# Query's second part in three passes instead of five, and the shared weights' remainders on GpSimd, in a transformer block

**Trace summary.** One profiled execution on the slowest core, in us unless ns is written; L12 is line 12 of the kernel. 1 busy time (PEld: TensorE's weight loads), 2 busy tenths in 40 slices (PEclk: granted clock), 3 DMA queues, 4 the chain that ended last, 5 costly groups with the idle time before them and its releaser, 6 DMA issues.

```text
span 652.4 us, 17464 instructions
## 1 busy us (share of the span) xinstructions
PE 639.1 (98%) x4877; PEld 618.1 (95%) x4878; DVE 505.6 (77%) x1553; ACT 377.5 (58%) x893; POOL 223.6 (34%) x326
## 2 busy tenths in 40 slices
PE   7999999999999999999999999999999999999997
PEld 7999999999999888889999999999999999999997
DVE  2568888888888888767878787878787878787863
ACT  1467676767766676535555555646464646464643
POOL 3233323333243210220343434343434343434340
PEclk9999999999999999999999999999999999999999
DMA  8356444555543333613454454545363635454452
GB/s 238 119 175 191 150 151 146 150 163 167 160 137 120 98 109 80 145 41 79 105 121 108 108 120 94 132 94 128 81 130 78 142 79 130 98 113 115 107 121 54
DMA packets 75044, 79.54 MB, mean 122 GB/s; under 512 B 6489, under 2 KB 66793, under 8 KB 75018
## 3 DMA queue, kind: packets, MB, share of 16 engines
q1 hardware_dynamic: 61498, 64.55, 33.4%
q0 software_dynamic: 11760, 12.31, 12.6%
q10 hardware_dynamic: 1760, 2.39, 1.2%
HBM read 51.91 MB, written 19.32 MB: 109 GB/s over the span
## 4 chain that ended last, share of the span: by engine, by line
PE 87%; DVE 5%; DMA 3%; issue 2%; ACT 1%; POOL 1%; ACTq 0%; DVEq 0%; POOLq 0%; SPq 0%
PE bank L1355 24%; PE bank L1320 12%; PE bank L1372 7%; PE bank L1131 6%; PE bank L1152 5%; PE bank L1212 4%; PE bank L1201 4%; PE bank L1373 3%; PE bank L1182 3%; PE bank L1334 2%; PE bank L1335 2%; PE bank L1336 2%; PE bank L1167 1%; PE bank L1170 1%; DMA base<-c_base 1%
## 5 line engine op out<-in xcount | busy, mean ns | idle before, releaser
L1859 DVE TENSOR_TENSOR s_inter<-s_gate,bank 128x384 f32<-128x384 f32 (+1 forms) x112 | 60.2, 539 | 43.4 <-PE bank L1355 35.0
L1372 PE MATMUL bank<-s_dn,s_in_hi 128*128 128x384 f32 (+1 forms) x287 | 87.6, 367 | 1.0 <-DVE s_in_lo L1867 1.0
L968 ACT ACTIVATE s_gate<-bank 128x384 f32<-128x384 f32 (+1 forms) x112 | 53.3, 477 | 58.1 <-PE bank L1355 58.1
L764 POOL DMA_INDIRECT result<-y_rows,put_idx x40 | 66.5, 1662 | 54.9 <-DVE y_rows L1846 39.3
L1355 PE MATMUL bank<-all_hiA,s_hi 128*128 (+4 forms) x210 | 73.8, 351 | 1.4 <-DVE s_inter L1859 1.3
L1373 PE MATMUL bank<-s_dn,s_in_lo 128*128 128x192 f32 (+1 forms) x287 | 72.1, 251 | 0.0
L1355 PE MATMUL bank<-all_B,s_hi 128*128 (+4 forms) x210 | 70.2, 334 | 0.0
L1355 PE MATMUL bank<-all_B,s_lo 128*128 (+4 forms) x210 | 70.2, 334 | 0.0
L1355 PE MATMUL bank<-all_loA,s_hi 128*128 (+4 forms) x210 | 70.0, 333 | 0.0
L1355 PE MATMUL bank<-all_hiA,s_lo 128*128 (+4 forms) x210 | 69.8, 332 | 0.0
L960 ACT ACTIVATE gate<-bank 116x192 f32<-116x192 f32 x80 | 26.5, 331 | 66.7 <-PE bank L1320 66.4
(11 more groups left out here) (242 smaller groups left out, 2116.7 us busy)
## 6 DMA issues: line engine op xcount, KB each, us to landing
raw_gu<-wgu SPq DMA_DIRECT2D x22, 464.0 KB, 3.7
raw_gu<-wgu SPq DMA_DIRECT2D x44, 232.0 KB, 4.9
patches<-xp SPq DMA_DIRECT2D x14, 588.0 KB, 4.4
down_w<-wdn SPq DMA_DIRECT2D x22, 348.0 KB
result<-s_rows POOLq DMA_DIRECT2D x12, 288.0 KB, 7.0
result<-h SPq DMA_DIRECT2D x16, 192.0 KB
yw_rows<-y SPq DMA_DIRECT2D x16, 192.0 KB
all_hiA<-y_hiA SPq DMA_DIRECT2D x16, 162.5 KB, 2.6
```

Of the source, the lines that this page charges most:

```text
L764: pool.indirect_dma_start(acc[:, :], bass.IndirectOffsetOnAxis(ap=put_idx[:, h:h + 1], axis=0), y_rows[:, h, :], None, compute_op=ALU.add) ...
L968: act.activation(s_gate[m % 2][0:r, 0:width], up_banks(m, alone)[0][0:r, 0:width], ACT.Silu).then_inc(s_gate_ready, 1)
L1372: pe.matmul(bank[0:r, 0:2 * D], s_in_hi[:, m, rows], s_dn[:, m, :], start=m == 0, stop=False)
L1859: dve.tensor_tensor(s_inter[m % 2][0:r, 0:width], s_gate[m % 2][0:r, 0:width], up, ALU.mult).then_inc(s_inter_ready, 1)
```

**Starting point.**

| | before |
|---|---|
| time, median of 3 runs | 655.39 us (654.05 to 657.38) |
| time of the profiled execution | 654.27 us |
| its span | 652.4 us |
| TensorE busy, whole span | 639.1 us (98%) |
| VectorE busy, whole span | 505.6 us (77%) |
| ScalarE busy, whole span | 377.5 us (58%) |
| GpSimd busy, whole span | 223.6 us (34%) |
| mean granted clock of TensorE | 0.997 |

**Computes.**

```python
def _layernorm(x, axis=-1, eps=1e-05):
    m = jnp.mean(x, axis=axis, keepdims=True)
    v = jnp.var(x, axis=axis, keepdims=True)
    return (x - m) / jnp.sqrt(v + eps)

# h: 16 images, each 197 image tokens and 128 text tokens, 192 wide (S = 325)
h = jnp.concatenate([tokens(x), txt], axis=1)
...
# attention, on _layernorm(h)
qkv = x @ W_qkv + b_qkv
q, k, v = jnp.split(qkv, 3, axis=-1)
scores = jnp.einsum('bsd,btd->bst', q, k) / dim_sqrt * M      # M: decay mask, 0.99 ** (i - j), causal
h = h + jnp.einsum('bst,btd->bsd', scores, v)
...
# mixture of experts, on _layernorm(h): 128 experts, best 6, capacity 192, and a shared expert
shared = jax.nn.silu(x @ Wsg) * (x @ Wsu) @ Wsd
h = h + routed + shared
```

**Change tried.** Query's weights are laid side by side in one tile, `qk`: 192 columns of hi, then 64 columns of the second part's lo, then 128 of the first part's lo. One pass with columns 128 to 256 as weights gives hi in rows 0 to 63 of the bank and lo in rows 64 to 127. So the second part takes three matmuls, and its two halves are added: ScalarE copies the lower half to SBUF, VectorE adds the upper one, ScalarE makes the two rounded copies, VectorE the remainder. The remainders of the shared expert's weights (`s_lo`, the lo columns of `s_dn`) are subtracted by GpSimd instead of VectorE, with one small piece (`s_dl`) left on VectorE. On VectorE the order of an image's step is changed, and on TensorE the first of the three score tiles goes ahead of the running counts.

```diff
-        qv_hi = sb("qv_hi", [128, 2, MC + D], F32R)
-        qv_lo = sb("qv_lo", [128, 2, MC + D], F32R)
+        qk = sb("qk", [128, 2, 2 * MC], F32R)
+        v_hi = sb("v_hi", [128, 2, D], F32R)
+        v_lo = sb("v_lo", [128, 2, D], F32R)
...
+        qB_sum = sb("qB_sum", [128, SP])
...
-        qA_ps, qB_ps = psum[7][:, 0:SP], psum[5][0:DB, 0:SP]
+        qA_ps, qB_ps = psum[7][:, 0:SP], psum[5][:, 0:SP]
...
+                def shared_lo(half, i):
+                    pool.wait_ge(s_hi_set, i + 1 + half * PIECES)
+                    cols = bass.ds(i * PIECE, PIECE)
+                    pool.tensor_tensor(s_lo[:, half, cols], raw_s[:, cols], s_hi[:, half, cols].bitcast(F32),
+                                      ALU.subtract).then_inc(s_lo_set, 1)
+
+                def shared_down_lo(i):
+                    pool.wait_ge(sd_hi_set, i + 1)
+                    rows = bass.ds(i * 2, 2)
+                    pool.tensor_tensor(s_dn[:, rows, D:2 * D], raw_sd[:, rows, :], s_dn[:, rows, 0:D].bitcast(F32),
+                                       ALU.subtract).then_inc(sd_lo_set, 1)
+
+                def shared_end_lo():
+                    pool.wait_ge(sd_hi_set, FM // 2 + 1)
+                    pool.tensor_tensor(s_dn[:, FM - 1, D:2 * D], raw_sd[:, FM - 1, :], s_dn[:, FM - 1, 0:D].bitcast(F32),
+                                       ALU.subtract).then_inc(sd_lo_set, 1)
+
+                def step(n, shared=None):
...
+                    if shared is not None:
+                        shared()
...
-                with pool.Fori(2, B - 2) as i:
-                    step(i)
+                with pool.Fori(2, SPLIT_AT[0]) as i:
+                    step(i, lambda: shared_lo(0, i - 2))
+                with pool.Fori(SPLIT_AT[0], SPLIT_AT[1]) as i:
+                    step(i, lambda: shared_down_lo(i - SPLIT_AT[0]))
+                step(SPLIT_AT[1], shared_end_lo)
+                with pool.Fori(SPLIT_AT[1] + 1, B - 2) as i:
+                    step(i, lambda: shared_lo(1, i - (SPLIT_AT[1] + 1)))
...
-                    act.activation(qB_hi[0:DB, :], qB_ps, ACT.Copy)
-                    act.activation(qB_hi[DB:128, :], qB_ps, ACT.Copy).then_inc(q_hi_ready, 1)
+                    act.activation(qB_sum[DB:128, :], qB_ps[DB:128, :], ACT.Copy).then_inc(qB_half, 1)
+                    act.wait_ge(qB_ready, n + 1)
+                    act.activation(qB_hi[0:DB, :], qB_sum[DB:128, :], ACT.Copy)
+                    act.activation(qB_hi[DB:128, :], qB_sum[DB:128, :], ACT.Copy).then_inc(q_hi_ready, 1)
...
-                    for ps, cols in ((qA_ps, slice(0, 128)), (qB_ps, slice(128, MC))):
-                        passes = ((n1["hiA"], qv_hi[:, 0, cols]), (n1["hiA"], qv_lo[:, 0, cols]), (n1["loA"], qv_hi[:, 0, cols]),
-                                  (n1["st"], qv_hi[:, 1, cols]), (n1["st"], qv_lo[:, 1, cols]))
-                        for i, (x, w) in enumerate(passes):
-                            if i == 3 and ps is qA_ps:
-                                pe.wait_ge(n1["s_lo"], n + 1)
-                            mm = pe.matmul(ps, w, x[:, :], start=i == 0, stop=i == 4)
-                        mm.then_inc(qk_mm, 1)
+                    passes = ((n1["hiA"], qk[:, 0, 0:128]), (n1["hiA"], qk[:, 0, 256:2 * MC]), (n1["loA"], qk[:, 0, 0:128]),
+                              (n1["st"], qk[:, 1, 0:128]), (n1["st"], qk[:, 1, 256:2 * MC]))
+                    for i, (x, w) in enumerate(passes):
+                        if i == 3:
+                            pe.wait_ge(n1["s_lo"], n + 1)
+                        mm = pe.matmul(qA_ps, w, x[:, :], start=i == 0, stop=i == 4)
+                    mm.then_inc(qk_mm, 1)
+
+                    pe.matmul(qB_ps[:, :], qk[:, 0, 128:256], n1["hiA"][:, :], start=True, stop=False)
+                    pe.matmul(qB_ps[0:DB, :], qk[:, 0, 128:MC], n1["loA"][:, :], start=False, stop=False)
+                    pe.matmul(qB_ps[:, :], qk[:, 1, 128:256], n1["st"][:, :], start=False, stop=True).then_inc(qk_mm, 1)
...
-                def score(n):
-                    pe.wait_ge(q_lo_ready, 2 * n + 2)
+                def score(n, parts=range(3)):
+                    if 0 in parts:
+                        pe.wait_ge(q_lo_ready, 2 * n + 2)
                     passes = ((n1["hiA"], qA_hi), (n1["hiA"], qA_lo), (n1["loA"], qA_hi), (n1["st"], qB_hi), (n1["st"], qB_lo))
-                    for t in range(3):
+                    for t in parts:
...
+                    if more:
+                        score(n + 1, [0])
                     if not isinstance(n, int) or n > 0:
                         running_counts(n - 1)
                     if more:
-                        score(n + 1)
+                        score(n + 1, [1, 2])
...
+                pe.wait_ge(sd_lo_set, FM // 2 + 1)
...
+                def query_sum(n):
+                    dve.wait_ge(qB_half, n + 1)
+                    dve.tensor_tensor(qB_sum[DB:128, :], qB_ps[0:DB, :], qB_sum[DB:128, :], ALU.add).then_inc(qB_ready, 1)
+
                 def query_lo_B(n):
                     dve.wait_ge(q_hi_ready, 2 * n + 2)
-                    dve.tensor_tensor(qB_lo[0:DB, :], qB_ps, qB_hi[0:DB, :].bitcast(F32), ALU.subtract).then_inc(q_lo_ready, 1)
+                    dve.tensor_tensor(qB_lo[0:DB, :], qB_sum[DB:128, :], qB_hi[DB:128, :].bitcast(F32),
+                                      ALU.subtract).then_inc(q_lo_ready, 1)
...
-                        best_of(n - 1)
+                        highest_of(n - 1)
                     else:
                         token_rows(n + 2)
                         token_stats(n + 2)
                     if more:
                         query_lo_A(n + 1)
+                        query_sum(n + 1)
                     if behind:
+                        left_of(n - 1)
+                    if more:
+                        query_lo_B(n + 1)
+                    if behind:
+                        if ahead:
+                            token_rows(n + 2)
                         chosen_of(n - 1)
                         if ahead:
-                            token_rows(n + 2)
+                            token_stats(n + 2)
                     if more:
-                        query_lo_B(n + 1)
-                    if ahead and behind:
-                        token_stats(n + 2)
+                        decay_of(n + 1, 0)
                     if behind:
                         chosen_weights(n - 1)
                     if more:
-                        decay(n + 1)
+                        decay_of(n + 1, 1)
+                        decay_of(n + 1, 2)
...
                 for h in range(2):
-                    ins = dve.tensor_tensor(qv_lo[:, h, 0:MC], m_ps[h][:, 0:MC], qv_hi[:, h, 0:MC].bitcast(F32),
+                    dve.tensor_tensor(qk[:, h, 256:2 * MC], m_ps[h][:, 0:128], qk[:, h, 0:128].bitcast(F32), ALU.subtract)
+                    ins = dve.tensor_tensor(qk[:, h, MC:256], m_ps[h][:, 128:MC], qk[:, h, 128:MC].bitcast(F32),
                                             ALU.subtract)
...
-                with dve.Fori(2, SPLIT_AT[0]) as i:
-                    step(i, lambda: shared_lo(0, i - 2))
-                with dve.Fori(SPLIT_AT[0], SPLIT_AT[1]) as i:
-                    step(i, lambda: shared_down_lo(i - SPLIT_AT[0]))
-                step(SPLIT_AT[1], shared_end_lo)
-                with dve.Fori(SPLIT_AT[1] + 1, B - 2) as i:
-                    step(i, lambda: shared_lo(1, i - (SPLIT_AT[1] + 1)))
+                with dve.Fori(2, B - 2) as i:
+                    step(i)
...
+                dve.wait_ge(sd_hi_set, FM // 2 + 1)
+                dve.tensor_tensor(s_dl[2 * LAST:, :], raw_sl[2 * LAST:, :], s_dl[2 * LAST:, :].bitcast(F32), ALU.subtract)
...
                 query_lo_A(last)
+                query_sum(last)
                 query_lo_B(last)
...
```

More of the change, by code:

```diff
@@ L366, in build @@
         q_lo_ready = sem("q_lo_ready")
+        qB_half = sem("qB_half")
+        qB_ready = sem("qB_ready")
         v_ready = sem("v_ready")
@@ L396, in build @@
         sd_hi_set = sem("sd_hi_set")
+        sd_lo_set = sem("sd_lo_set")
         gu_ps = psum[0:2]
@@ L720, in patch_low @@
                                        ALU.subtract).then_inc(p_split, 1)
-                def step(n):
+                def shared_lo(half, i):
[13 more added lines that the diff above has]
+                def step(n, shared=None):
                     begun = isinstance(n, int) and n == 0
@@ L806, in _ @@
                 act.wait_ge(v_raw_set, 1)
-                act.activation(qv_hi[:, :, MC:MC + D], raw_v, ACT.Copy).then_inc(v_hi_set, 1)
+                act.activation(v_hi[:, :, :], raw_v, ACT.Copy).then_inc(v_hi_set, 1)
                 act.wait_ge(m_set, 1)
                 for h in range(2):
-                    ins = act.activation(qv_hi[:, h, 0:MC], m_ps[h][:, 0:MC], ACT.Copy)
+                    ins = act.activation(qk[:, h, 0:MC], m_ps[h][:, 0:MC], ACT.Copy)
```

(35 more changed lines are left out.)

**Predicted.** The prediction took TensorE to bound the images stage: 3.2 us gained in 14 middle steps, less 1.2 us at the ends, a gain of 2.0 us. It forecast 653.4 us, 8 times in 10 between 650.2 and 656.8.

**Outcome.** Slower: a run takes 2.2% more time than it did.

The kernel became slower: 670.42 us (median of 4 runs, 669.18 to 671.75) beside 656.38 us for the kernel before, a ratio of 1.0224 with a 95% interval of 1.0202 to 1.0246, or about 14 us. (The ratios in this text are the recorded estimates; they differ in the last digits from the quotients of the two medians.) The profiled execution of after has a span of 669.3 us; its text input landed 1.6 us later than in the trace of before, so the two spans differ by more than the medians.

The account below looks back on a forecast made before the run.

Parts of the forecast that it names:

- TensorE bounds the images stage, so each matmul taken from it shortens the step: Images stage: TensorE, busy 25.00 of 25 us, sets the time; less in its queue shortens the step unless new waits appear.
- Two matmuls of ten are worth 0.28 us per image: Query on TensorE: matmuls start 0.14 us apart, so dropping two gives back about 0.28 us per image, 4.5 us in 16.
- The sum's chain fits under tokens and value, with 0.05 us of new wait: Middle steps: roughly 0.9 us more latency before scores just fits, perhaps 0.05 us new wait; gain 0.23 us in 14 steps.
- GpSimd's part more than pays for the sum: VectorE's step: moving a 0.64 us remainder to mostly idle GpSimd outweighs VectorE's extra sum of about 0.48 us.
- The new order takes the remainder earlier: VectorE's step: query's second-part remainder, late before because of other work placed ahead of it, is taken earlier; no separate size.
- The first and last image lose 0.6 us each: Ends of the images stage: little other work covers the longer chain; 0.6 us lost for each, net of the shorter query.
- The strongest way to the other side: Every step: running counts or scores wait some 0.5 us for VectorE, outweighing the two matmuls' gain; time near 659 us.

**Why the prediction was wrong.**

The prediction was 653.4 us, between 650.2 and 656.8; measured were 670.42 us beside 656.38 for the kernel before. The main cause is the sum of the two halves, ScalarE's copy, VectorE's addition and ScalarE's wait for it, which stands in the chain of waits that sets each image's step: with everything of the change kept but this sum, the kernel took 654.69 us beside 655.55, as long as the kernel before. Part of the sum's cost shows in the trace as a longer VectorE instruction, which then overlapped GpSimd's new subtraction; how much of the loss that is was not separated.

- *TensorE bounds the images stage, so each matmul taken from it shortens the step.* This is the step that failed. It rested on TensorE's 25.00 us busy in 25. With the two matmuls left out and nothing added, the kernel took 654.71 us beside 655.30, and the step stayed at 13.49 us: the 0.29 us turned into waiting for VectorE. The step was set by a loop: VectorE's residual to query's last remainder 7.39 us, scores, turn and ScalarE's split 3.44 us, VectorE's split to the next residual 2.65 us, 13.48 us together. The signs were in the trace of before: the scores began 0.06 us after the remainder, and the weight load of the logits waited up to 0.3 us for VectorE in each step (2.3 us in 8 of them), while the matmul rows, whose ends are modelled, showed no gap. The Trainium skill, in Perfetto Trace Analysis, Identifying the Most-Contended Engine, says that the busy share of matmuls is not a good measure of how close one is to the roofline, because pipelined instructions look smaller in the trace, and has headroom judged by MFU and by the busy share of weight loads. This case agrees that the share of matmuls misleads: 25.00 of 25 us busy, and nothing gained by less work; the weight loads, at 23.75 of 25 us, did not show it either.
- *Two matmuls of ten are worth 0.28 us per image.* Right as a size: query went from 1.62 to 1.33 us. It lay off the path.
- *The sum's chain fits under tokens and value, with 0.05 us of new wait.* Wrong. The phases from value to the scores' end waited 0.97 us more per step, the step went from 13.48 to 14.13 us, and the twelve steps from image 2 to image 14 took 6.95 us more. The new order puts the sum and the second part's remainder ahead of the choice of experts on VectorE, so the choice ended 8.09 us behind the residual, where it was 6.53 us; TensorE's running counts began 0.06 us behind it, and the second turn waited 0.26 us for ScalarE's work on the counts. An instruction of the sum's shape, put alone into the kernel before for 13 images, cost 6.9 us (662.42 beside 655.55).
- *GpSimd's part more than pays for the sum.* Wrong. 0.64 us left VectorE, but 0.06 us came free there with that part alone, and the kernel took 654.42 us beside 655.30. The instruction's place at the loop's end was taken by an idle 0.66 us and by a slower full-count instruction. With the whole change that stretch, from VectorE's split to the next residual, even grew from 2.65 to 2.80 us, as the full-count instruction took 0.82 us beside GpSimd's subtraction; with the sum left out it took 0.42 us and the stretch 2.41.
- *The new order takes the remainder earlier.* Right: the remainder ended 6.97 us behind the residual, the sum ahead of it, where it had ended 7.39. That the choice came later for it, and the counts behind the choice, was not weighed. The new order was a help all the same: with the old order and all else of the change, the kernel took 678.78 us, not 670.42. ScalarE then waits 2.22 us per step for the sum instead of 1.06, and everything behind it in its queue is late.
- *The first and last image lose 0.6 us each.* The mechanism was right, the size was not, and image 1 was left out: TensorE stood 1.18 us for the remainder in image 0, 2.28 us in image 1 (0.73 before) and 2.01 us in image 15 (0.37 before). With five passes kept for these three images the kernel took 664.66 us, 5.8 us less than with the whole change (4.7 us less when each is measured against the kernel before of its own series). Behind the two longer waits the granted clock was at 0.58 and 0.50 in 2 us stretches, so that the scores of image 15 took 2.79 us where they took 1.68. The prediction had no term for the clock.
- *The strongest way to the other side* named the right wait, scores and counts for VectorE, at 0.5 us a step and 659 us; it was 0.97 us a step, less 0.29 given back, and the ends came on top.

**What to carry to other kernels.**

An engine that shows as always busy need not set the pace of a loop: follow one step from an instruction round to the same instruction in the next step, over all engines, and see whether the sum of work and hand-overs is the whole step; to shorten what lies outside that ring gains nothing (0.29 us of matmuls here), and what is put into it is paid in full (0.49 us cost 0.63 here). Trading TensorE passes for a copy, an addition and a second copy on two other engines adds two hand-overs, and it moves every later instruction of those engines, which can make them meet others that they did not meet before; an engine that works in order passes the wait on to all that stands behind it. Look at the first and last round of a pipelined loop by themselves: little work covers a longer chain there.

**What the runs showed of the hardware.**

In the kernel after TensorE's granted clock was 1.00 up to two waits of 2.28 and 2.01 us in the images stage, and 0.58 and 0.50 (1.2 GHz for most or all of the stretch) in the microseconds behind them; behind a wait of 1.18 us in image 0 of the same execution it stayed at 1.00. With the sum left out, and the waits at 0.62 and 0.37 us, it was 1.00 in both stretches of 25 us around them.

VectorE's full-count instruction (128x192, two inputs in SBUF) took 0.42 us in the kernel before and up to 0.82 us in after, where it runs beside GpSimd's subtraction; with the sum left out, when only the last 0.21 us of that subtraction overlapped it, it took 0.42 us again. Lines of after:

```profile
185.30 1.17 POOL L730 TENSOR_TENSOR s_lo<-raw_s,s_hi  x1
...
185.35 0.49 DVE L1598 TENSOR_TENSOR y_B<-bank,y_B 64x325 fp32r<-64x325 f32 x1
185.87 0.81 DVE L1723 SCALAR_TENSOR_TENSOR images_full<-late,room,images_full 128x192 f32<-128x192 f32 x1
```

The split at 185.35, which reads one of its inputs from a PSUM bank, kept its 0.49 us beside the same GpSimd instruction. The Trainium skill, in SBUF — State Buffer, Who interferes with whom, says that a VectorE instruction with two SBUF inputs contends with a GpSimd instruction that reads SBUF, and one with at most one does not; these rows agree.

VectorE's loop over the images ends with an idle 0.66 us ahead of the next residual when its last instruction is a reciprocal of 0.18 us; with a 0.64 us subtraction behind the reciprocal, the idle time was 0.17 us ahead of the subtraction and 0.10 us ahead of the residual. Behind the last step of the loop in the kernel after, the next instruction started 0.03 us behind the same reciprocal. What fills the 0.66 us was not traced.
